# A transformer block on one core: three casts per batch move from GpSimd to ScalarE, with new order tables and a new PSUM plan

## The chip, the core and the metric

The kernel runs on one core of a Trainium2 chip. The core has five engines that run side by side, each with its own in-order queue: TensorE (PE in the profile, its weight loads PEld), VectorE (DVE), ScalarE (ACT), GpSimd (POOL) and SyncE (SP, which here only starts DMAs). They meet at semaphores alone. The metric is the device time of the run in microseconds, lower is better. Matmuls write into PSUM, which has eight banks; DRAM here is the chip's HBM.

## The reference

For x of shape 16 x 256 x 128 the block computes a layer norm, an attention of 16 heads with head size 8, and a three-layer feed-forward net (FFN) with sign weights, and adds both to x:

```
xn   = layernorm(x)
q, k, v = (xn @ w.T * s + b  for w_q, w_k, w_v)      # heads of size 8
attn = softmax(q @ k.T / sqrt(8))                    # per batch and head, 256 x 256
ctx  = attn @ v;  a = ctx @ w_o.T * s_o + b_o
h = relu(s0 * concat(xn, -xn) @ sign(k0)) * 2        # 512
h = relu(s1 * h @ sign(k1)) * 2                      # 512
out = x + a + s2 * h @ sign(k2)                      # 128
```

## The kernel before

All is done batch by batch (16 batches of 256 tokens), head by head. **Attention.** Each head is computed twice on TensorE: the scores for the row maxima (`max_bank`, L965, reduced by VectorE into `neg_max`, L725), and 17 heads later (`EXP_LAG`) the scores again, transposed and with the negated maxima as extra rows (`exp_bank`, L970), from which ScalarE takes the exponentials (`probs`, L566). Both have two PSUM banks, used in turn, so head h waits until head h-2 has been read. To keep the accuracy of float32, q is split into three bf16 parts and k into two f16 parts: ScalarE scales q or k out of PSUM (`qk`, L590 and L608), GpSimd casts the highest part (`cast_q`, `cast_k`), takes the rest, casts the middle part of q (`cast_q_mid`) and takes the last rest. The parts go by DMA to a scratch in DRAM and come back replicated as `q_rows` and `k_rows` (eight loads per batch), three batches deep. The maxima take a like way: GpSimd splits them into three parts, TensorE transposes them (`maxT0`, `maxT1`, L992, one per half of the heads), ScalarE copies them and two DMAs put them into `q_rows`. Context matmuls (L984) come in four groups of eight per batch: `ctx0_0` and `ctx0_1` for the first eight heads, `ctx1_0` and `ctx1_1` for the others. VectorE turns each pair out of PSUM (`turned0`, `turned1`, L733), GpSimd normalises, VectorE turns back, TensorE projects (`o`, L1098), and VectorE adds up the result (`outs`).

**FFN.** Layer 0 (L1030) has two halves, `l0_0` and `l0_1`, the second of which waits for the first; layer 1 (L1057) has four, `l1_0` to `l1_3`; layer 2 (L1089) is `l2`. After layers 0 and 1 ScalarE takes the high part (`r0a`, `r0b`, `r1a`, `r1b`, L619) and VectorE the rest (L752), under the same names in VectorE's table. `xT` is the transpose of the normalised x (L999), `v` the V projection (L1021), `qk_0` and `qk_1` the two halves of the q and k projections (L1009 to L1015).

**What sets the order.** Time is counted in slots, one per head: slot s has the maxima scores of head s and the exponential scores of head s-17, s counting on through all batches (16 per batch). Behind them each engine issues the jobs that its table (`PE_AT`, `ACT_AT`, `DVE_AT`, `POOL_AT`, `SP_AT`, L44 to L52) puts at that slot: job w of batch b stands at slot 16 b + table[w], in batches 0 to 2 and 13 to 15 shifted by a second table (`..._LATER`). Jobs of one slot run in the order of the table. A slot is no time: an engine goes through its list as fast as its semaphores let it, and slots of different engines meet only where one waits for the other. Below, "slot 12" means a slot whose number modulo 16 is 12.

**PSUM.** Four banks hold max and exp scores; the other four (`work0` to `work3`) are shared by the jobs by the table `BANK` (L89). Before a job writes, `take_bank` (L925) waits until what the job before it on that bank left has been read: for `ctx0` and `ctx1` that is VectorE's turn, for the layers 0 and 1 VectorE's rest.

Of the kernel before, what the change touches and what calls it, by code (L numbers as in the profile page):

```python
# [48 lines left out]
POOL_AT = {"q_rest": 30, "split0": 55, "q_mid": 33, "q_lo": 35, "q_hi": 29, "ctxn": 88, "split1": 57, "y": 70, "k_lo": 29,
           "norm": 21, "xT_lo": 24, "k_hi": 25, "xres": 29}  # L50
SP_AT = {"k_store": 21, "q_store": 29, "out": 102, "x": -6, "max1": 58, "rows": 32, "max0": 48}


PE_LATER = {("l1_0", 0): -3, ("l1_0", 15): -1, ("l0_1", 0): -2, ("o", 14): 3, ("l0_0", 0): -2, ("xT", 0): -1, ("xT", 1): -5,
# [3 lines left out]
ACT_LATER = {("r0a", 0): -2, ("r0a", 1): -1, ("max1", 0): -1, ("max1", 15): -1, ("r0b", 0): 3, ("r0b", 13): 2, ("r0b", 15): 1,  # L58
             ("q", 0): 4, ("q", 1): 1, ("q", 2): -1, ("q", 13): -1, ("max0", 0): 1, ("k", 0): -5, ("k", 1): 3, ("k", 13): 2,
             ("r1b", 0): -2, ("r1b", 2): 1, ("r1b", 13): -1, ("v", 15): 4, ("ffn", 14): -1, ("ffn", 15): -1, ("r1a", 0): -3,  # L60
             ("r1a", 2): 1, ("xT", 15): 1}
DVE_LATER = {("back", 13): 1, ("back", 14): 1, ("outs", 0): 1, ("outs", 1): 1, ("outs", 2): -1, ("outs", 15): -2, ("r1b", 1): 1,
             ("r1b", 2): 1, ("r1b", 15): 1, ("stats", 0): -4, ("stats", 1): -1, ("stats", 2): 7, ("stats", 14): -1,
             ("r1a", 2): 1, ("r1a", 13): 1, ("r1a", 15): 1, ("meanvar", 1): 5, ("meanvar", 2): 4, ("meanvar", 13): 1,
             ("turned0", 13): 1, ("turned0", 14): 3, ("turned0", 15): 1, ("rden", 0): -1, ("rden", 1): -1, ("rden", 13): 2,
             ("rden", 14): -3, ("rden", 15): 3, ("turned1", 14): -7}
POOL_LATER = {("q_rest", 0): -4, ("q_rest", 2): 4, ("q_rest", 13): 1, ("q_rest", 14): 4, ("q_rest", 15): 2, ("split0", 0): -4,
              ("split0", 1): -2, ("split0", 2): -3, ("split0", 13): -1, ("split0", 14): -1, ("q_mid", 0): -1, ("q_mid", 2): 1,
# [1124 lines left out]
```

## Time and profile before

| what | before |
|---|---|
| runs of the kernel | 294.85, 295.04, 295.48 us (median 295.04) |
| the profiled execution | 294.85 us |
| its span, first to last instruction | 293.0 us |
| mean granted clock of TensorE | 0.963 of 2.4 GHz |
| busy: TensorE, VectorE, ScalarE, GpSimd | 93%, 84%, 75%, 52% of the span |

Busy time of TensorE counts matmuls whose ends are modelled and overlap, so a TensorE busy throughout can still have small gaps between starts; the distance from one start to the next tells more. In a timeline row "x4" is four instructions merged, and a bracket at its end tells how long the engine was idle before it, and what ended that.

### The profile page before, as it was taken

The page shows a single profiled execution, that of the slowest core. Times are in us where ns is not written, and L with a number is a line of the kernel's source. Part 1 is how long each engine was busy: PE and PEld are TensorE (multiplying, and loading weights), DVE is VectorE, ACT ScalarE, POOL GpSimd, SP SyncE. Part 2 cuts the span into 40 slices and gives each one's busy share as a digit, 9 for nine tenths or more (in the row PEclk, how much of TensorE's full clock was granted, in tenths as well). Part 3 has the DMA queues.
Part 4 walks back from the last instruction along what each step waited for, and adds up shares of the span by engine and source line. Part 5 has one row for each costly group of instructions (what it writes and reads, how often), then busy time and mean ns, then how long its engine had stood idle before and what let it go on. Part 6 is the DMA issues. An engine that isn't in the chain of part 4 may idle for free.

```text
span 293.0 us, 10539 instructions
## 1 busy us (share of the span) xinstructions
PE 273.5 (93%) x3924; PEld 185.3 (63%) x3924; DVE 246.0 (84%) x495; ACT 219.3 (75%) x456; POOL 151.0 (52%) x376
## 2 busy tenths in 40 slices
PE   4659699999999999999999999999999999999893
PEld 4235375757676776767585867677676758675442
DVE  4654969998989899998989898999999898999522
ACT  2431349889888888979888888888897988777880
POOL 6045446464929293746657382927475575421311
PEclk9557989999999999999999999999999999999999
DMA  5032403232323324142413232332424132320001
GB/s 134 28 122 60 144 19 113 62 111 68 100 76 86 112 58 131 51 126 67 127 36 112 80 106 91 97 101 57 130 60 120 42 106 74 107 74 4 22 22 36
DMA packets 27395, 23.95 MB, mean 82 GB/s; under 512 B 4674, under 2 KB 24146, under 8 KB 27346
## 3 DMA queue, kind: packets, MB, share of 16 engines
q1 hardware_dynamic: 27218, 22.89, 26.2%
q8 instruction: 32, 0.52, 0.8%
q10 hardware_dynamic: 128, 0.39, 0.4%
q14 instruction: 17, 0.14, 0.1%
HBM read 15.47 MB, written 7.34 MB: 78 GB/s over the span
## 4 chain that ended last, share of the span: by engine, by line
PE 88%; DVE 6%; ACT 2%; issue 1%; ACTq 1%; DMA 1%; POOL 0%; POOLq 0%
PE work L984 21%; PE work L1057 20%; PE max_bank L965 14%; PE exp_bank L970 9%; PE work L1089 5%; PE work L1030 4%; PE work L1014 3%; PE work L1098 3%; PE work L1021 3%; DVE neg_max L725 2%; PE work L1010 2%; PE work L999 2%; PE work L992 2%; DVE r_lo L752 1%; PE work L1009 1%
## 5 line engine op out<-in xcount | busy, mean ns | idle before, releaser
L725 DVE TENSOR_REDUCE neg_max<-max_bank 128x2 f32<-128x512 f32 x256 | 167.9, 678 | 22.0 <-PE max_bank L965 18.7
L566 ACT ACTIVATE probs<-exp_bank 128x512 f32<-128x512 f32 x256 | 145.4, 597 | 27.2 <-PE exp_bank L970 22.6
L965 PE MATMUL max_bank<-k_rows,q_rows 48*128 48x256 f16 x512 | 88.7, 271 | 1.5 <-DVE neg_max L725 1.3
L970 PE MATMUL exp_bank<-q_rows,k_rows 51*128 51x256 bf16 x512 | 87.6, 271 | 1.3 <-ACT probs L566 1.2
L984 PE MATMUL work<-probs,v_ext 128*32 128x256 f32 x1024 | 65.0, 383 | 0.2
L1057 PE MATMUL work<-r_hi,w 64*128 64x256 f16 x512 | 61.5, 274 | 0.1
L1057 PE MATMUL work<-r_lo,w 64*128 64x256 f16 x512 | 61.2, 273 | 0.0
L965 PEld LDWEIGHTS max_bank<-k_rows,q_rows 48*128 48x128 bf16 x512 | 40.2, 95 | 25.4 <-DVE neg_max L725 13.8
L970 PEld LDWEIGHTS exp_bank<-q_rows,k_rows 51*128 51x128 f16 x512 | 39.5, 94 | 9.5 <-ACT probs L566 3.3
L752 DVE SCALAR_TENSOR_TENSOR r_lo<-work,r_hi 128x512 f16<-128x512 f32 x64 | 43.3, 679 | 1.7 <-ACT r_hi L619 1.7
L619 ACT ACTIVATE r_hi<-work 128x512 f16<-128x512 f32 x64 | 36.9, 603 | 9.5 <-PE work L1057 3.9
L984 PEld LDWEIGHTS work<-probs,v_ext 128*32 128x32 f32 x1024 | 28.7, 109 | 23.9 <-issue 10.2
L446 POOL CAST max_part<-neg_max 128x16 bf16<-128x16 f32 x32 | 6.3, 196 | 48.1 <-DVE neg_max L725 48.1
L1057 PEld LDWEIGHTS work<-r_hi,w 64*128 64x128 f16 x512 | 25.6, 95 | 5.7 <-PE work L1057 0.3
L1057 PEld LDWEIGHTS work<-r_lo,w 64*128 64x128 f16 x512 | 25.8, 96 | 3.3 <-issue 0.3
L401 POOL TENSOR_TENSOR xT_lo<-xT,xT_hi 128x256 f16<-128x256 f32 x15 | 10.1, 671 | 31.8 <-ACT xT_hi L584 31.8
L464 POOL TENSOR_TENSOR ctxn<-turned,rden 128x128 f32<-128x128 f32 x32 | 12.4, 408 | 19.0 <-DVE rden L741 19.0
L733 DVE STREAM_TRANSPOSE turned<-work 128x256 f32<-128x256 f32 x32 | 14.2, 445 | 9.4 <-PE work L984 9.3
L1030 PE MATMUL work<-xT_hi,w 64*128 64x256 f16 x128 | 16.6, 280 | 2.3 <-DVE w L831 1.9
L1089 PE MATMUL work<-w,r_hi 128*128 128x128 f16 x128 | 16.8, 225 | 0.0
L1089 PE MATMUL work<-w,r_lo 128*128 128x128 f16 x128 | 16.8, 225 | 0.0
L1030 PE MATMUL work<-xT_lo,w 64*128 64x256 f16 x128 | 16.4, 278 | 0.0
(105 smaller groups left out, 404.1 us busy)
## 6 DMA issues: line engine op xcount, KB each, us to landing
q_rows<-q_scratch SPq DMA_DIRECT2D x64, 96.0 KB
k_rows<-k_scratch SPq DMA_DIRECT2D x60, 96.0 KB
q_scratch<-q_part SPq DMA_DIRECT2D x16, 192.0 KB, 2.0
xin<-x SPq DMA_DIRECT2D x16, 128.0 KB, 2.2
k_scratch<-k_part SPq DMA_DIRECT2D x16, 128.0 KB, 2.3
out<-outs SPq DMA_DIRECT2D x16, 128.0 KB, 2.6
q_rows<-max_rows SPq DMA_DIRECT2D x64, 6.0 KB
k_rows<-k_scratch ACTq DMA_DIRECT2D x4, 96.0 KB
```

The costliest lines, as they stand in the source:

```text
L464: last = nc.gpsimd.tensor_tensor(ctxn[:, :, half, :, :], both[:, :, :, 0:DH], rden[:, half, :, :].unsqueeze(3).to_broadcast([P, SEQ // TUR ...
L566: nc.scalar.activation(probs[h // HALF][:, h % HALF, :, :].rearrange("p k q -> p (k q)"), exp_bank[h % 2][:, :], ACT.Exp, scale=EXP_SCALE) ...
L619: nc.scalar.activation(dst[:, 2 * k:2 * k + 2, :].rearrange("p m t -> p (m t)"), bank[:, :], ACT.Relu).then_inc(ready, 1)
L725: nc.vector.tensor_reduce(out=neg_max[:, h // HALF, h % HALF // 2, h % 2, :], in_=max_bank[h % 2][:, :].rearrange("p (q k) -> p q k", q=TT ...
L733: nc.vector.transpose(turned[:, half, :, :].rearrange("p b c -> p (b c)"), psum(f"ctx{half}")[:, 0:SEQ]).then_inc(ctx_turned, 1)
L752: nc.vector.scalar_tensor_tensor(out=lo[:, 2 * k:2 * k + 2, :].rearrange("p m t -> p (m t)"), in0=bank[:, :], scalar=0.0, in1=hi[:, 2 * k: ...
L965: last = mm(max_bank[h % 2][:, t * SEQ:(t + 1) * SEQ], q[:, t * P:(t + 1) * P], k, start=True, stop=True)
L970: last = mm(exp_bank[h % 2][:, t * SEQ:(t + 1) * SEQ], k[:, t * P:(t + 1) * P], q, start=True, stop=True)
L984: last = mm(bank[VC * j:VC * (j + 1), 0:SEQ], v[:, first:first + VC], probs[half][:, h, kt, :], start=g == kt == 0, stop=g == 1 and kt == ...
L1030: yield mm(bank[:, m * SEQ:(m + 1) * SEQ], w0[rows, c:c + P], part[b % 3][rows, :], start=first and m == n == 0, stop=not first and n == 1 ...
L1057: yield mm(bank[:, (m % 2) * SEQ:(m % 2 + 1) * SEQ], w1[rows, kk, m * P:(m + 1) * P], part[rows, kk, :], start=first and kk == n == 0, sto ...
L1089: last = mm(bank[:, t * HID:(t + 1) * HID], part[:, kk, t * P:(t + 1) * P], w2[:, kk, :], start=kk == n == 0, stop=kk == FB - 1 and n == 1)
```

## The change

ScalarE now makes the three casts of each batch from 1 to 15 (for batch 0 it did before), right behind the scaling of q and of k, and the middle part of q as a job of its own, `q_mid`. GpSimd loses them. All order tables are new, and so is the table of PSUM banks.

```diff
-PE_AT = {"l1_0": -1, "l0_1": -8, "o": 60, "l0_0": -9, "xT": -20, "ctx0_0": 24, "qk_0": -19, "l1_1": 0, "ctx0_1": 26, "l1_3": 4,
+PE_AT = {"l0_0": -18, "maxT0": 12, "ctx0_0": 28, "ctx1_0": 33, "l1_3": -6, "o": 50, "ctx0_1": 28, "l2": 7, "l0_1": -18,
...
-BANK = {"l0a": 0, "l0b": 3, "l1a": 3, "l1b": 1, "q": 2, "k": 0, "ctx0": 2, "ctx1": 2, "maxT0": 1, "maxT1": 0, "xT": 0, "v": 0,
+BANK = {"l0a": 2, "l0b": 3, "l1a": 0, "l1b": 1, "q": 0, "k": 1, "ctx0": 3, "ctx1": 2, "maxT0": 2, "maxT1": 0, "xT": 3, "v": 2,
         "o": 1, "l2": 3}
...
-        def cast_k(engine, eng, b):
-
-            eng.wait_ge(k_scaled, b + 1)
-            at_least(eng, k_stored[(b - 1) % 2], 16 * ((b - 1) // 2 + 1))
-            engine.tensor_copy(k_part[:, 0, :], qk[:, 1, :]).then_inc(k_hi_ready, 1)
...
                     elif job == "q" and b > 0:
                         scale_q(b)
+                        cut_q_hi(b)
+                    elif job == "q_mid" and b > 0:
+                        cut_q_mid(b)
                     elif job == "k" and b > 0:
                         scale_k(b)
+                        cut_k_hi(b)
```

`cast_q` and `cast_q_mid` go like `cast_k`. The functions `cut_q_hi`, `cut_q_mid` and `cut_k_hi` were there for batch 0; each is one ScalarE copy that waits for the step before it and for the store of the batch before:

```
            def cut_k_hi(b):

                act.wait_ge(k_scaled, b + 1)
                at_least(act, k_stored[(b - 1) % 2], 16 * ((b - 1) // 2 + 1))
                nc.scalar.activation(k_part[:, 0, :], qk[:, 1, :], ACT.Copy).then_inc(k_hi_ready, 1)
```

In every steady batch (3 to 12), TensorE's jobs now stand at slots 0 (`qk_1`), 1 (`ctx1`, both groups), 2 (`o`, `maxT1`), 3 (`xT`, `v`), 4 and 5 (`l1_0`, `l1_1`), 7 (`l2`), 9 and 10 (`l1_2`, `l1_3`), 12 (`maxT0`, `ctx0`, both groups), 14 (`l0_0`, `l0_1`) and 15 (`qk_0`); slots 6, 8, 11 and 13 have scores alone.

**Order on TensorE, around the two context groups of ctx0, mid-kernel.** Before (the last half of layer 0, scores, ctx0; `work2` is bank 2; one group stands here, the second two slots on):

```order
L1030 MATMUL work3<-xT_lo0,w0 128x256
L965 MATMUL max_bank1<-k_rows2,q_rows2 128x256
L970 MATMUL exp_bank0<-q_rows1,k_rows1 128x256
L965 MATMUL max_bank1<-k_rows2,q_rows2 128x256
L970 MATMUL exp_bank0<-q_rows1,k_rows1 128x256
L984 MATMUL work2<-probs0,v_ext1 32x256 x16
```

After (line numbers are 19 lower):

```order
L973 MATMUL work2<-ident16,max_part 128x128
L965 MATMUL work3<-probs0,v_ext0 32x256 x16
L946 MATMUL max_bank1<-k_rows2,q_rows2 128x256
L951 MATMUL exp_bank0<-q_rows1,k_rows1 128x256
L946 MATMUL max_bank1<-k_rows2,q_rows2 128x256
L951 MATMUL exp_bank0<-q_rows1,k_rows1 128x256
L946 MATMUL max_bank0<-k_rows2,q_rows2 128x256
L951 MATMUL exp_bank1<-q_rows1,k_rows1 128x256
L946 MATMUL max_bank0<-k_rows2,q_rows2 128x256
L951 MATMUL exp_bank1<-q_rows1,k_rows1 128x256
L1011 MATMUL work2<-xT_hi1,w0 128x256
L1011 MATMUL work3<-xT_hi1,w0 128x256
```

Layer 0 stood ahead of ctx0 and in other banks; now both groups of ctx0 go into bank 3, and two slots of scores later layer 0 takes banks 2 and 3.

**Order on VectorE, mid-kernel.** Before, from layer 1's first rest (r1a) over turned1, r1b, r0a and the reciprocals to r0b and turned0:

```order
L752 SCALAR_TENSOR_TENSOR r_lo<-work,r_hi 128x512
L725 TENSOR_REDUCE neg_max<-max_bank 128x2
L733 STREAM_TRANSPOSE turned<-work 128x256
L725 TENSOR_REDUCE neg_max<-max_bank 128x2
L752 SCALAR_TENSOR_TENSOR r_lo<-work,r_hi 128x512
L725 TENSOR_REDUCE neg_max<-max_bank 128x2
L752 SCALAR_TENSOR_TENSOR r_lo<-work,r_hi 128x512
L741 RECIPROCAL rden<-turned 128x32
L725 TENSOR_REDUCE neg_max<-max_bank 128x2 x2
L752 SCALAR_TENSOR_TENSOR r_lo<-work,r_hi 128x512
L725 TENSOR_REDUCE neg_max<-max_bank 128x2
L733 STREAM_TRANSPOSE turned<-work 128x256
```

After, from r1a over turned0, r1b, three maxima, r0a and r0b to turned1:

```order
L733 SCALAR_TENSOR_TENSOR r_lo<-work,r_hi 128x512
L714 STREAM_TRANSPOSE turned<-work 128x256
L733 SCALAR_TENSOR_TENSOR r_lo<-work,r_hi 128x512
L706 TENSOR_REDUCE neg_max<-max_bank 128x2 x3
L733 SCALAR_TENSOR_TENSOR r_lo<-work,r_hi 128x512
L706 TENSOR_REDUCE neg_max<-max_bank 128x2
L733 SCALAR_TENSOR_TENSOR r_lo<-work,r_hi 128x512
L706 TENSOR_REDUCE neg_max<-max_bank 128x2
L714 STREAM_TRANSPOSE turned<-work 128x256
```

The turn of ctx0 now stands ahead of r1b, three maxima and r0a, where before it came last of that row.

**Order on ScalarE, around the scalings of k and q, mid-kernel.** Before:

```order
L608 ACTIVATE qk<-work,k_bias,rows_scale 128x256
L566 ACTIVATE probs<-exp_bank 128x512 x2
L590 ACTIVATE qk<-work,k_bias,rows_scale 128x256
L566 ACTIVATE probs<-exp_bank 128x512 x4
L574 ACTIVATE max_rows<-work 48x128
```

After:

```order
L585 ACTIVATE qk<-work,k_bias,rows_scale 128x256
L592 ACTIVATE k_part<-qk 128x256
L543 ACTIVATE probs<-exp_bank 128x512
L567 ACTIVATE qk<-work,k_bias,rows_scale 128x256
L574 ACTIVATE q_part<-qk 128x256
L543 ACTIVATE probs<-exp_bank 128x512
L551 ACTIVATE max_rows<-work 48x128
L543 ACTIVATE probs<-exp_bank 128x512
L579 ACTIVATE q_part<-q_rest 128x256
```

Each scaling has its cast behind it, with one exponential between the pairs, and the middle part of q follows two exponentials later.

## Rows read from the trace of the kernel before

**Rows 1.** The page: busy times, and slices of the span (40).

```profile
PE 273.5 (93%) x3924; PEld 185.3 (63%) x3924; DVE 246.0 (84%) x495; ACT 219.3 (75%) x456; POOL 151.0 (52%) x376
...
PE   4659699999999999999999999999999999999893
...
PEclk9557989999999999999999999999999999999999
```

**Rows 2.** Busy time by window: us, each engine (instructions), clock, DMA share, GB/s.

```profile
130.00:145.90 15.90, 15.90 (x247) 11.12 (x245) 14.79 (x30) 13.48 (x30) 9.47 (x23) 1.00 0.33 99
```

**Rows 3.** The chain that ended last: start us, us, what.

```profile
82.36 0.64 PE work L1098 x4
...
145.94 0.64 PE work L1098 x4
```

**Rows 4.** The instructions of max_bank: least/median/most ns, first and last start.

```profile
L965 PE MATMUL max_bank<-k_rows,q_rows x512: 266/269/418, 25.5 to 273.8; 48*128 48x256 f16 x171
```

**Rows 5.** Timeline of ScalarE in the start-up: start us, us, instruction.

```profile
11.21 0.56 ACT L608 ACTIVATE qk<-work,k_bias,rows_scale 128x256 f32<-128x256 f32 x1 [2.75 <-PE work L1014]
11.81 0.42 ACT L615 ACTIVATE k_part<-qk 128x256 f16<-128x256 f32 x1
12.13 0.55 ACT L590 ACTIVATE qk<-work,k_bias,rows_scale 128x256 f32<-128x256 f32 x1
```

**Rows 6.** Timeline of TensorE over one batch, mid-kernel.

```profile
129.97 0.71 PE L1098 MATMUL work<-w_sb,ctxT 128*128 128x128 f32 x4
130.52 0.38 PE L999 MATMUL work<-ident,xn 128*128 128x128 f32 x2
130.74 0.22 PE L1089 MATMUL work<-w,r_hi 128*128 128x128 f16 x1
...
131.73 0.28 PE L965 MATMUL max_bank<-k_rows,q_rows 48*128 48x256 f16 x1
...
133.17 0.27 PE L965 MATMUL max_bank<-k_rows,q_rows 48*128 48x256 f16 x1
...
137.00 0.23 PE L992 MATMUL work<-ident,max_part 128*128 128x128 bf16 x1
137.17 0.28 PE L965 MATMUL max_bank<-k_rows,q_rows 48*128 48x256 f16 x1
...
138.27 0.27 PE L970 MATMUL exp_bank<-q_rows,k_rows 51*128 51x256 bf16 x1
...
138.50 0.27 PE L970 MATMUL exp_bank<-q_rows,k_rows 51*128 51x256 bf16 x1
...
138.81 1.93 PE L984 MATMUL work<-probs,v_ext 128*32 128x256 f32 x32
140.67 0.28 PE L965 MATMUL max_bank<-k_rows,q_rows 48*128 48x256 f16 x1
...
141.34 0.27 PE L965 MATMUL max_bank<-k_rows,q_rows 48*128 48x256 f16 x1
...
144.73 0.66 PE L1021 MATMUL work<-w_sb,xT 128*128 128x128 f32 x4
145.32 0.28 PE L965 MATMUL max_bank<-k_rows,q_rows 48*128 48x256 f16 x1
```

**Rows 7.** Timeline of VectorE: start-up (first row), and mid-kernel.

```profile
25.97 3.08 DVE L725 TENSOR_REDUCE neg_max<-max_bank 128x2 f32<-128x512 f32 x5 [6.06 <-PE max_bank L965]
...
140.81 0.45 DVE L733 STREAM_TRANSPOSE turned<-work 128x256 f32<-128x256 f32 x1 [0.16 <-PE work L984]
141.18 0.65 DVE L725 TENSOR_REDUCE neg_max<-max_bank 128x2 f32<-128x512 f32 x1
141.76 0.67 DVE L752 SCALAR_TENSOR_TENSOR r_lo<-work,r_hi 128x512 f16<-128x512 f32 x1
142.35 0.67 DVE L725 TENSOR_REDUCE neg_max<-max_bank 128x2 f32<-128x512 f32 x1
```

**Rows 8.** VectorE's maxima by source line: least/median/most ns.

```profile
L725 DVE TENSOR_REDUCE neg_max<-max_bank x256: 626/681/693, 26.0 to 274.1; 128x2 f32<-128x512 f32 x128
```

More of the change, by code:

```diff
@@ L49 @@
[L49 to L54, printed above, removed]
[3 rows of a table removed]
[L58 to L66, printed above, removed]
@@ L83 @@
-FIRST_SLOT = -112
-END_SLOT = BATCH * HEADS + 112
+PE_AT = {"l0_0": -18, "maxT0": 12, "ctx0_0": 28, "ctx1_0": 33, "l1_3": -6, "o": 50, "ctx0_1": 28, "l2": 7, "l0_1": -18,
+         "xT": -29, "l1_1": -11, "qk_0": -17, "maxT1": 18, "l1_0": -12, "v": 3, "ctx1_1": 33, "l1_2": -7, "qk_1": -16}
+ACT_AT = {"max1": 18, "ffn": 9, "r1b": -4, "r1a": -6, "r0b": -17, "xT": -27, "k": -16, "q": -15, "r0a": -18, "max0": 11, "v": 7,
+          "q_mid": -13}
+DVE_AT = {"outs": 50, "r0a": -17, "r1a": -4, "meanvar": -38, "r0b": -16, "back": 42, "stats": -41, "turned0": 28, "r1b": -4,
+          "turned1": 33, "rden": 37}
@@ new lines @@
+POOL_AT = {"xT_lo": 24, "xres": 22, "k_lo": 33, "q_lo": 37, "ctxn": 90, "split1": 64, "q_rest": 35, "y": 64, "norm": 13,
+           "split0": 56}
+SP_AT = {"max0": -3, "rows": -21, "max1": 4, "k_store": -33, "q_store": -26, "x": -63, "out": 46}
+PE_LATER = {("l0_0", 0): -1, ("l0_0", 1): -1, ("l0_0", 2): -1, ("maxT0", 2): -2, ("maxT0", 15): -2, ("ctx0_0", 14): -3,
[5 rows of a table added]
+ACT_LATER = {("ffn", 0): -2, ("ffn", 1): -1, ("ffn", 2): -2, ("ffn", 13): 1, ("ffn", 15): -2, ("r1b", 0): -1, ("r1b", 1): 2,
[3 rows of a table added]
+DVE_LATER = {("outs", 14): 4, ("outs", 15): 7, ("r1a", 0): -1, ("r1a", 2): -1, ("meanvar", 0): 2, ("meanvar", 1): 2,
+             ("meanvar", 2): 11, ("r0b", 0): -1, ("r0b", 15): -1, ("back", 13): 1, ("back", 14): 3, ("back", 15): 7,
+             ("stats", 0): -3, ("stats", 1): -1, ("stats", 2): 12, ("turned0", 13): 4, ("turned0", 14): 4, ("r1b", 0): 1,
+             ("r1b", 1): 1, ("r1b", 14): 1, ("r1b", 15): 1, ("turned1", 15): 1, ("rden", 1): -1, ("rden", 2): -1,
+             ("rden", 13): 4, ("rden", 14): -3}
@@ new lines @@
+SP_LATER = {("max0", 0): 2, ("max0", 1): 1, ("max0", 14): -3, ("max0", 15): 2, ("rows", 0): 4, ("rows", 1): -1,
+            ("rows", 13): -3, ("rows", 15): -2, ("max1", 0): -1, ("max1", 1): -1, ("max1", 2): 2, ("max1", 13): -1,
+            ("k_store", 0): -3, ("k_store", 1): -3, ("k_store", 2): 3, ("k_store", 14): 2, ("q_store", 0): 12,
+            ("q_store", 13): -1, ("q_store", 15): -3, ("x", 0): 1, ("x", 1): -2, ("x", 13): 2, ("x", 15): 1, ("out", 0): -2,
+            ("out", 1): 4, ("out", 13): -2, ("out", 15): 3}
```

41 lines of the change are left out of this document (9 added, 32 removed), and 11 rows, old and new, of tables (ACT_LATER, PE_LATER).

## Prediction

> **What bounds the kernel now.** I read the page's busy shares and slices first: TensorE is busy 93% of the span and shows 9 in every slice from 12% to 92% of it, VectorE is close behind [rows 1]. The window over one batch in mid-kernel tells the same in finer grain: of 15.90 us TensorE is busy in all, VectorE in 14.79, ScalarE in 13.48, GpSimd in 9.47, at a granted clock of 1.00 [rows 2]. In the chain of work that ended last, the output projection returns every 15.89 us: (145.94 - 82.36) / 4 [rows 3]. So in steady state TensorE streams without a wait, 15.89 us a batch, and a new order gains nothing there unless it removes gaps between its kinds of work; what it can do is bring in a wait. VectorE has only 1.1 us to spare in a batch, so any wait that it and TensorE form with each other costs time. The start (up to 25.5 us, where the first score matmuls go) and the end (from 273.8 us, the last for maxima, on) follow other chains [rows 4].
>
> **The casts.** Three casts per batch, for 15 batches, leave GpSimd. It has 6.4 us of idle time in a batch already (15.90 - 9.47), so this alone gains nothing. ScalarE gets them. In the start-up ScalarE already does this pair: the scaling starts at 11.21, its cast at 11.81, the next scaling at 12.13 [rows 5]. So behind a scaling the cast adds 0.32 us, and the scaling holds the engine 0.60 us instead of the 0.45 or so that I estimate for it where nothing waits for its result (a cast of 0.42 is followed after 0.32, so 0.56 less the same 0.10): 2 x 0.47 + 0.32 = 1.3 us a batch. ScalarE's 13.48 busy becomes 14.7 of a batch of 16 us. That is still covered, provided the exponentials, on which TensorE waits two slots later, are not pushed back further than that. I walked ScalarE's new order through a batch and found each exponential done before its buffer is wanted, two of them by under 0.1 us; I cost the casts at nothing and keep a rival for it.
>
> **The order in steady state.** The 16 slots of a batch are now costed from the start times of TensorE's rows [rows 6]. Slot with scores alone: 0.23 (138.27 to 138.50). Slot with a quarter of layer 1: 1.10 (137.17 to 138.27). From a score to the first matmul of a context or 128-row group: 0.31 (138.50 to 138.81). Two context groups: 1.86 (138.81 to 140.67). Output projection 0.55 (129.97 to 130.52), transposes of x 0.22 (to 130.74), layer 2 0.99 (to 131.73), transposed maxima 0.17 (137.00 to 137.17), V 0.59 (144.73 to 145.32). A scores-and-half-of-layer-0 slot is 0.67 (140.67 to 141.34).
> From the start of ctx1 to the start of ctx0 the new order has: 1.86 + slot 2 (0.31 + 0.55 + 0.17) + slot 3 (0.31 + 0.22 + 0.59) + four slots of layer 1 (4.40) + three of scores alone (0.69) + slot 7 (0.31 + 0.99) + slot 12 up to ctx0 (0.31 + 0.12) = 10.83 us. The 0.12 is the transposed maxima running straight into context matmuls, which no row shows; it lies between 0.07, one such matmul after a context group, and the 0.17 before scores, and I take the middle.
> From ctx0 back to ctx1 TensorE alone would need 1.86 + 0.23 + slot 14 (0.23 + 0.44 + 0.44) + 1.44 for the two slots with the q/k projection (131.73 to 133.17) + 0.31 = 4.95, plus a wait inside slot 14: both halves of layer 0 now stand back to back, and the second waits for the first half's last matmul to finish. A matmul of 0.27 [rows 6] plus some 0.06 for the semaphore, against the 0.11 from one pair to the next (0.44 for four), makes that 0.22 (between 0.1 and 0.3). So 5.17, and a batch by TensorE alone is 16.00.
>
> **The wait that is new.** ctx0 and the second half of layer 0 now share PSUM bank 3, with only two score groups between them. Layer 0 must wait until VectorE has turned ctx0 out. VectorE starts that 2.00 us after the first context matmul (138.81 to 140.81) and needs 0.45, so layer 0 can start 2.5 us after ctx0, not 2.32 [rows 6, 7]. What follows is set by VectorE: ctx1 now lies in bank 2 with the first half of layer 0 and waits for the rest r0a, and in VectorE's queue there stand, after the turn, r1b, three maxima, then r0a. Spacing by its rows: turn to next 0.37, r_lo to maxima 0.59, maxima to maxima 0.60 ((3.08 - 0.68) / 4), maxima to r_lo 0.58, and r_lo itself 0.68 [rows 7]. So 2.00 + 0.37 + 3 x 0.60 + 0.58 + 0.68 + 0.05 for the semaphore = 5.48 us from ctx0 to ctx1, against TensorE's 5.17. The batch becomes 10.83 + 5.48 = 16.31 us, +0.42 on 15.89. What waits behind is TensorE itself, first at layer 0, then at ctx1. The pattern ctx0(b) then layer 0(b+3) occurs for b = 0 to 12: 13 x 0.42 = +5.4 us. VectorE has idle time elsewhere in the batch (16.31 - 14.8), but not on this stretch.
>
> **Start and end.** Before the first scores the kernel now does all four quarters of layer 1 (two before) and layer 0 of batch 1, and leaves the q/k projection of batch 1 for later. By 25.5 us, where the granted clock leaves its lower level of 1.2 GHz [rows 1], l1_0, x of batch 1, l1_1 and most of l1_2 fit; left are about 0.1, l1_3 with 0.22 + 0.87, layer 0 with 0.44 + 0.22 + 0.44, so the first scores come 2.3 us later. That work is then missing from the next slots, where TensorE partly idled for VectorE; of 2.3 us I let 1.0 remain (range 0 to 2.3). At the end, layer 1 of batch 15 is done before slot 236 instead of in slots 236 to 244. Slots 236 to 255 take 16.9 us now (256.9, from the output projection at 82.36 and the period, to 273.8). TensorE's new sum there is 13.8 (six context groups 6.5, nineteen scores 4.4, the rest 2.9), VectorE's 14.1, and each waits somewhat for the other: I take 15.3, so -1.6 (range 0 to -3.1). Behind slot 255 the same exponentials, context groups and output projections remain.
>
> **The sum:** +5.4 + 1.0 - 1.6 = +4.8 us on the profiled execution, 294.85 (span 293.0 and 1.85 around it), which lies 0.19 under the median 295.04: 299.7 us.
>
> **A rule weighed.** VectorE's maxima take 626/681/693 ns (least, median, most) over 256, with GpSimd busy some 60% of the time beside them [rows 2, 8]: the longest lies 12 ns over the median, so nothing in them looks held up by GpSimd, and my sum gives the lighter GpSimd no credit on VectorE. The Trainium skill, Perfetto Trace Analysis, Optimizing Scalar/DVE Operations, says that the two engines share an SBUF read port, so that work moved between them might not help; casts moved off both would by that rule free VectorE, and the sum would be that of rival F instead of 299.7.
>
> **Rivals.** (B) ScalarE becomes late. For it: 1.3 us more work, exponentials now behind a scaling and its cast; against: ScalarE keeps 1.6 us of idle time in a batch of 16.3. If one exponential per batch holds TensorE 0.3 us: 13 x 0.3 more, 303.6.
> (C) The bank waits are hidden: VectorE reaches the turn and r0a before TensorE needs them. It decides whether ctx0 to ctx1 takes 5.17 rather than 5.48. Then 13 x 0.11 = 1.4, +1.0 - 1.6: 295.7.
> (D) Not slower: as C, and the FFN work that was moved forward is absorbed in the start where TensorE idled (0 instead of +1.0), while the last slots give all that TensorE saves (-3.1). 1.4 - 3.1 = -1.7: 293.1. It decides at slots 236 to 255: under 14 us there, it holds. For it: TensorE has idle time between 25 and 40 us; against: VectorE's 14.1 there.
> (E) The rows of q and k come late. The q projection is now 16 slots ahead of its use and was 18; its q_mid waits in ScalarE's queue and then the store and eight loads in SP's. My walk leaves 2 us. If not, 0.5 us a batch more: 306.
> (F) VectorE's instructions get shorter, since GpSimd works less beside them. At most the 55 ns from median to least for each of three casts, 0.17 us a batch, and VectorE is what I expect to be waited for: 299.7 - 13 x 0.17 = 297.5. Against it stands the narrow spread [rows 8].
>
> **How the numbers follow.** Forecast 0.56 (its own range 296.5 to 303, from 0.37 to 0.50 a batch and the two bounds of start and end), B 0.14, C 0.10, D 0.12, E 0.04, F 0.04. The range 295.0 to 304.5 leaves out D and E and the thin ends. A measurement of this kernel can tell about 0.2% from no change, that is 0.6 us. Slower: forecast, B, E, F and half of C, 0.83. Same: the other part of C, 0.05. Faster: 0.12.
>
> **What would show it.** Right: output projections 16.3 us apart; TensorE idle before layer 0 with VectorE's turn as releaser, and before ctx1 with r_lo; VectorE back to back from the turn to r0a; no idle time of TensorE that ScalarE or a DMA ends. Wrong: a period at or under 15.9; the first scores before 27 us; idle time of TensorE ended by probs (B) or by q_rows (E).

## The result, and the profile after

| | before | after |
|---|---|---|
| median of the timed runs | 294.95 us (294.41 to 295.48, 4 runs) | 304.17 us (302.47 to 306.15, 4 runs) |
| ratio after / before | | 1.032, 95% interval 1.027 to 1.037 |
| the profiled execution (its span) | 294.85 us (293.0) | 306.29 us (304.3) |

The change makes the kernel 9.2 us slower, where 4.8 was forecast. The profiled execution lies 2.1 us over the median, and the account below is made against that execution. It isn't like every other: over all executions on record the kernel before takes 293.98 to 298.63 us (medians of 11 from 295.94 to 296.83 beside the later runs), and the kernel after 302.26 to 309.31 us (21 executions, median 305.05).

The page of the kernel after (against [rows 1]): busy times, TensorE by slice, its granted clock by slice.

```profile
PE 279.4 (92%) x3924; PEld 184.0 (60%) x3924; DVE 247.0 (81%) x495; ACT 232.8 (77%) x501; POOL 136.2 (45%) x331
...
PE   5568989999999999999999999999999999979884
...
PEclk9659999999999999999999999999999999986999
```

ScalarE has gained 13.5 us of work and GpSimd lost 14.8: those are the casts. In the middle TensorE shows 9 throughout, as before. New is a hole near the end, with a lower clock beside it.

**Steady state.** The chain that ended last, kernel after (against [rows 3]): the output projections.

```profile
141.04 0.64 PE work L1079 x4
...
157.53 0.64 PE work L1079 x4
```

The period is 16.49 to 16.50 us, against 15.89 before and 16.31 forecast. Where it goes shows in the timeline of TensorE from ctx0 to ctx1 of one batch (against [rows 6]):

```profile
149.70 1.93 PE L965 MATMUL work<-probs,v_ext 128*32 128x256 f32 x32
151.57 0.28 PE L946 MATMUL max_bank<-k_rows,q_rows 48*128 48x256 f16 x1
...
151.92 0.27 PE L946 MATMUL max_bank<-k_rows,q_rows 48*128 48x256 f16 x1
152.30 0.29 PE L1011 MATMUL work<-xT_hi,w 64*128 64x256 f16 x2
...
152.63 0.29 PE L1011 MATMUL work<-xT_lo,w 64*128 64x256 f16 x2
152.97 0.28 PE L1011 MATMUL work<-xT_hi,w 64*128 64x256 f16 x2
...
154.97 0.27 PE L951 MATMUL exp_bank<-q_rows,k_rows 51*128 51x256 bf16 x1
155.27 1.94 PE L965 MATMUL work<-probs,v_ext 128*32 128x256 f32 x32
```

From the last score at 151.92 to layer 0 it is 0.38 us where 0.11 is the normal step: 0.27 of wait. Between the two halves of layer 0 it is 0.34, so 0.23 of wait. And the same stretch on VectorE (against [rows 7]): the turn, r1b, three maxima, r0a.

```profile
151.71 0.45 DVE L714 STREAM_TRANSPOSE turned<-work 128x256 f32<-128x256 f32 x1 [0.39 <-PE work L965]
152.08 0.65 DVE L733 SCALAR_TENSOR_TENSOR r_lo<-work,r_hi 128x512 f16<-128x512 f32 x1
152.65 1.88 DVE L706 TENSOR_REDUCE neg_max<-max_bank 128x2 f32<-128x512 f32 x3
154.45 0.68 DVE L733 SCALAR_TENSOR_TENSOR r_lo<-work,r_hi 128x512 f16<-128x512 f32 x1
```

VectorE is back to back from the turn to r0a, and r0a ends at 155.13, 0.14 us before ctx1 starts. So the turn releases layer 0 (it ends at 152.16, layer 0 starts at 152.30; run 9 tests that). Before ctx1 no wait shows: it starts 0.30 us behind the last score (154.97), and the step there was 0.31 in the kernel before, where [rows 6] have no wait. From ctx0 to ctx1 it is 5.57 us, against 5.48 forecast. Around the rest of the batch it is 10.93, against 10.83.

**The end.** The starts of the 256 maxima of VectorE and of the 256 exponentials of ScalarE give a clock of the program's own, in slots. In steady state these distances repeat to 0.02 us between kernels with the same tables, so stretches of different kernels can be compared. In us:

```
stretch                          before   after   after - before
start of maxima 0 to 28           26.49    25.09    (see the start, below)
slot 28, from the span's start    52.46    52.5       0.0
slot 28 to 220                   189.79   196.4      +6.6
slot 220 to 236                   15.60    16.32     +0.7
slot 236 to 255                   16.29    20.13     +3.8
slot 255 to last exponential      11.16    11.27     +0.1
```

Of the difference of 11.3 us all but 0.1 is in two places: the period, and slots 236 to 255. The latter by window (us, busy time of TensorE, its loads, VectorE, ScalarE, GpSimd, granted clock, DMA share, GB/s):

```profile
266.00:268.00 2.00, 2.00 (x32) 0.90 (x34) 2.00 (x4) 1.39 (x4) 0.00 (x0) 1.00 0.43 123
268.00:270.00 2.00, 0.84 (x16) 0.26 (x8) 0.94 (x2) 0.77 (x2) 0.77 (x4) 1.00 0.28 82
270.00:272.00 2.00, 1.31 (x24) 0.73 (x24) 1.38 (x3) 1.08 (x2) 0.07 (x1) 1.00 0.00 0
272.00:274.00 2.00, 2.00 (x17) 1.08 (x9) 1.38 (x3) 0.60 (x1) 0.00 (x0) 0.56 0.00 0
274.00:276.00 2.00, 1.62 (x14) 0.60 (x12) 1.74 (x3) 1.36 (x3) 0.00 (x0) 0.50 0.01 3
```

From 268.9 to 270.2 TensorE, VectorE and ScalarE all stand idle, and from 272 the granted clock is at its lower level, 1.2 GHz, for some 7 us. What they waited for is in the chain that ended last:

```profile
263.48 0.68 SPq L328
264.21 0.65 SPq L328
264.90 0.65 SPq L328
265.60 4.55 DMA q_rows<-q_scratch
270.19 0.28 PE max_bank L946
```

These are the q rows of batch 15: the last load lands 4.55 us after its issue, and slot 240, the first of that batch, starts behind it.

Not every execution seems to have that fall of the clock. At half clock for 7 of 304 us it takes 0.011 off the mean granted clock. Of the 21 executions, five have a mean clock of 0.964 to 0.966 and take 305.05 to 306.29 us (the profiled one is among them), and six have 0.974 or 0.975 and take 302.26 to 303.73 us; likewise four have 0.988 or 0.989 with 306.10 to 306.80 us, and three 0.997 or 0.998 with 304.33 to 304.66 us. That fits a fall at the end in about half of them. Only the profiled execution has a trace, so this is an inference.

### The profile page after: what moved, and what is told of

It is laid out like the page before. It is cut to its first block, busy times and chain, and to the rows that moved or that the text cites. A ratio compares the mean times of both kernels' runs of the same rounds, so it can differ in the third digit from the quotient of the medians.

```text
span 304.3 us, 10539 instructions
## 1 busy us (share of the span) xinstructions
PE 279.4 (92%) x3924; PEld 184.0 (60%) x3924; DVE 247.0 (81%) x495; ACT 232.8 (77%) x501; POOL 136.2 (45%) x331
## 4 chain that ended last, share of the span: by engine, by line
PE 82%; ACT 4%; DVE 4%; issue 3%; DMA 2%; SPq 2%; POOL 1%; ACTq 1%; POOLq 0%
PE work L965 19%; PE work L1038 18%; PE max_bank L946 12%; PE exp_bank L951 8%; PE work L1011 6%; PE work L1070 5%; PE work L1079 3%; PE work L995 3%; PE work L1002 2%; ACT probs L543 2%; PE work L980 2%; PE work L991 2%; DMA q_rows<-q_scratch 1%; DVE neg_max L706 1%; PE work L973 1%
## 5 line engine op out<-in xcount | busy, mean ns | idle before, releaser
L965 PE MATMUL work<-probs,v_ext 128*32 128x256 f32 x1024 | 62.9, 382 | 1.0 <-ACT probs L543 0.5
L946 PEld LDWEIGHTS max_bank<-k_rows,q_rows 48*128 48x128 bf16 x512 | 39.0, 95 | 33.6 <-DVE neg_max L706 12.9
L596 ACT ACTIVATE r_hi<-work 128x512 f16<-128x512 f32 x64 | 37.7, 596 | 19.3 <-PE work L1038 8.8
L965 PEld LDWEIGHTS work<-probs,v_ext 128*32 128x32 f32 x1024 | 32.1, 109 | 21.0 <-issue 5.4
L951 PEld LDWEIGHTS exp_bank<-q_rows,k_rows 51*128 51x128 f16 x512 | 37.7, 95 | 7.6 <-ACT probs L543 3.8
```

Source lines behind the costliest of these rows:

```text
L596: nc.scalar.activation(dst[:, 2 * k:2 * k + 2, :].rearrange("p m t -> p (m t)"), bank[:, :], ACT.Relu).then_inc(ready, 1)
L946: last = mm(max_bank[h % 2][:, t * SEQ:(t + 1) * SEQ], q[:, t * P:(t + 1) * P], k, start=True, stop=True)
L951: last = mm(exp_bank[h % 2][:, t * SEQ:(t + 1) * SEQ], k[:, t * P:(t + 1) * P], q, start=True, stop=True)
L965: last = mm(bank[VC * j:VC * (j + 1), 0:SEQ], v[:, first:first + VC], probs[half][:, h, kt, :], start=g == kt == 0, stop=g == 1 and kt == ...
```

## The experiments

The maxima and exponentials give each run's stretch from slot 220 to the last exponential: 43.05 us before, 47.72 after. With the period it tells more than the median, in which the start is mixed in.

**1. The casts alone.** The kernel before, its tables and banks unchanged, with the casts on ScalarE:

```diff
                     elif job == "q" and b > 0:
                         scale_q(b)
+                        cut_q_hi(b)
+                    elif job == "q_mid" and b > 0:
+                        cut_q_mid(b)
                     elif job == "k" and b > 0:
                         scale_k(b)
+                        cut_k_hi(b)
```

> The kernel before with the three casts of each batch on ScalarE and nothing else moved. My theory (the casts are hidden, the order of work costs the time): 294.9 us within 0.6, output projections 15.9 us apart, no idle time of TensorE ended by probs beyond that of before. Rival (ScalarE becomes late and holds TensorE): 0.3 us or more a batch, 299 us or more, with idle time of TensorE ended by probs.

302.76 us (301.99 to 303.48), ratio 1.023 (1.020 to 1.027); period 16.32. The rival won: in the old order the casts cost 0.43 us a batch. Timeline of ScalarE in this run:

```profile
153.00 0.58 ACT L583 ACTIVATE qk<-work,k_bias,rows_scale 128x256 f32<-128x256 f32 x1
153.60 0.42 ACT L590 ACTIVATE k_part<-qk 128x256 f16<-128x256 f32 x1
153.93 1.06 ACT L541 ACTIVATE probs<-exp_bank 128x512 f32<-128x512 f32 x2
```

And at the same place in the kernel before:

```profile
149.41 0.58 ACT L608 ACTIVATE qk<-work,k_bias,rows_scale 128x256 f32<-128x256 f32 x1
149.86 1.35 ACT L566 ACTIVATE probs<-exp_bank 128x512 f32<-128x512 f32 x2
```

From the scaling to the exponential behind it: 0.45 before, 0.93 with the cast between (0.60 + 0.33). The exponential of slot 1 comes 0.5 us later, and the maxima of slot 3, whose score group waits for it, 0.35 later; 0.08 more is lost at slot 7.

**2. The tables alone.** The kernel after, with the casts back on GpSimd right ahead of the subtractions:

> The changed kernel with the three casts back on GpSimd, each right ahead of the subtraction that reads it; tables and banks are those of the change. My theory: output projections 16.5 us apart and 303 to 306 us, as the changed kernel; the casts wait for nothing new, but the rows of the last batch may come up to 1 us later still. Rival (the casts on ScalarE cost 0.2 us a batch of what the change lost): a period of 16.3 and 301 us or less.

304.76 us (302.25 to 308.49), ratio 1.029 (1.024 to 1.034). The output projections:

```profile
157.38 0.64 PE work L1095 x4
...
173.88 0.64 PE work L1095 x4
```

The period is 16.50 with the casts or without, and the maxima of a steady batch stand at the same distances to 0.02 us. So in the steady state of the new order the casts on ScalarE are free and the tables alone cost the 0.61 us. The two halves of the change don't add up: 0.43 a batch and 0.61 a batch apart, 0.61 together. The rows of batch 15 came in time here (slot 236 to 240: 3.97 us, against 5.39 after), so with them on ScalarE the casts take part in the lateness at the end; the expectation had it the other way round. The clock fell all the same, at 282.4 us, and from slot 220 on it takes 46.56 us, 1.2 less than after.

**3. The casts apart from the scalings**, in the old order (`"k_hi": -14, "q_hi": -13, "q_mid": -11` as jobs of their own in ScalarE's table):

> The kernel before with the casts on ScalarE, but each cast some slots behind its scaling (k two to four slots, q three) instead of right behind it. With the casts right behind the scalings this order had a period of 16.3 us, since two exponentials of each batch came 0.5 us later and TensorE waited 0.35 and 0.07 us for them. Theory (what costs is the place in ScalarE's queue: 0.15 us of wait for the scaling and 0.32 us of cast ahead of an exponential that TensorE wants): a period of 15.9 to 16.0 us and 295 to 297 us. Rival (ScalarE has too little time left in that order wherever the casts stand): 16.2 us or more a batch, 300 us or more.

301.59 us (300.06 to 302.79), ratio 1.017 (1.013 to 1.021); period 16.09, and slot 3 is back at its old distance. So 0.23 of the 0.43 was the place. The other 0.2 is lost at slot 7, ahead of which two exponentials are still 0.3 and 0.4 us late. The expectation missed in both: the period was to be 15.9 to 16.0, and the time 295 to 297 us. Of the time, 1.1 us are lost between slots 28 and 32, once.

**4. Without the k rows of batch 15:**

```diff
                     elif job == "rows" and b > 0:
-                        load_k(sp, b)
+                        if b < BATCH - 1:
+                            load_k(sp, b)
                         load_q(sp, b)
```

TensorE's wait for the rows is shortened with them, and the scores of batch 15 then use the k rows of batch 12, so that its output is another.

> The changed kernel without the four loads of k rows of batch 15 (the scores of that batch then use the k rows of batch 12, so this part of the output is another). The loads of q rows are then issued some 3.3 us earlier. My theory (TensorE's idle time near 268 us, waiting for q rows, and the fall of its granted clock behind it make the end long): no idle time ended by q rows there, granted clock 1.0 through 270 to 285 us, and 4 to 6 us less than the changed kernel's profile: 298 to 301 us. Rival (the slots 236 to 255 are long in themselves, by their order): under 1.5 us less.

304.92 us (302.37 to 306.67), ratio 1.028 (1.023 to 1.034): no gain. The theory's 298 to 301 us missed. The rival's number came true, but not its reason, since slots 236 to 255 do get shorter. The windows of this run tell why:

```profile
270.00:272.00 2.00, 1.51 (x26) 0.63 (x24) 1.62 (x3) 1.09 (x2) 0.83 (x4) 1.00 0.03 8
...
280.00:282.00 2.00, 1.24 (x22) 0.50 (x16) 1.83 (x5) 1.45 (x4) 0.00 (x0) 1.00 0.03 6
282.00:284.00 2.00, 1.58 (x10) 0.44 (x10) 1.46 (x3) 1.76 (x4) 0.61 (x3) 0.81 0.00 0
284.00:286.00 2.00, 2.00 (x14) 1.19 (x17) 0.00 (x0) 1.11 (x3) 0.22 (x1) 0.50 0.00 0
```

The wait for the q rows is gone, and slots 236 to 255 take 16.17 us, 3.96 less than after. But the clock falls all the same, 11 us later, and the stretch behind slot 255 takes 13.94 instead of 11.27. From slot 220 to the last exponential 46.44: 1.3 us are won of 4.7. The price of the low clock can be read here: slots 240 to 255 take 12.20 us at 1.00 and 14.74 in the kernel after, where it lies on them, so 2.5 us. The next run, where the rows are late but the clock stays up, has 12.20 there too.

**5. TensorE kept busy in the wait** (16 transposes into a score bank while it waits for the rows of batch 15):

> The changed kernel with 16 transposes of 128x128 (some 1.8 us of TensorE work whose result nobody reads) put in the place where TensorE waits for the rows of batch 15. The rows come no earlier. Theory (the wait itself costs 2 us or so, and the fall of the granted clock behind it some 3 us more): the clock stays at 1.0 behind the wait and the time is 2 to 4 us less than the changed kernel's, 300 to 302 us. Rival (the clock falls there for another reason, or its fall costs nothing since VectorE sets the pace): no change within 1 us.

305.69 us (305.58 to 306.93), ratio 1.034 (1.030 to 1.037). The clock stays at 1.00 behind the wait, as expected, and falls at 285.6 instead, for half as long; slot 236 to 240 grows by 0.47. From slot 220 on 47.05: 0.7 us won, where 2 to 4 were expected.

**6. Rows in time and fill.** The k rows of batch 15 go over GpSimd's queue, and slots without other work get transposes that nobody reads:

```diff
+FILL, FILL_SLOTS = 3, (*range(245, 258), *range(269, 273))
...
                 scores(s)
+                if s in FILL_SLOTS and not due(PE_AT, PE_LATER, s):
+                    pe.wait_ge(out_ready, 13 if s < 258 else 14)
+                    for _ in range(FILL):
+                        nc.tensor.transpose(work[1][:, 0:P], ident[:, :], ident[:, :])
```

> The changed kernel with the k rows of batch 15 loaded over GpSimd's queue, so that the q rows of that batch are issued some 3 us earlier, and with three transposes (0.33 us of TensorE work that nobody reads) behind the scores of each slot from 245 to 257 and 269 to 272 that has no other work. Theory (two costs at the end: rows that come late, and TensorE work that is too thin behind slot 240, so that the granted clock falls for 7 us wherever the thin part is; this is why taking the rows' wait away alone gained nothing): granted clock 1.0 from slot 220 to the last context group, and 3 to 4.5 us less than the changed kernel from slot 220 to the end. Rival (the clock falls whatever TensorE does there, or its fall costs nothing): less than 1.5 us.

306.70 us (303.99 to 307.48), ratio 1.034 (1.029 to 1.038). The clock stays at 1.00 to the end of the contexts, but from slot 220 on it takes 47.0 us, as the rival has it: the fill itself costs 1.6 us in slots 236 to 255. So the same with one transpose per slot, in slots 245 to 257 alone:

> The run with fill matmuls and k rows over GpSimd's queue, with one transpose (0.11 us) instead of three behind the scores of the slots from 245 to 257 that have no other work, and none later. With three the clock stayed at 1.0, but the fill itself lengthened slots 236 to 255 by 1.6 us and the slots behind 268 by 0.8. Theory: one is enough to keep the clock and costs 0.3 us at most: 44 us from slot 220 to the last exponential, 3 to 4 us less than the changed kernel's. Rival (one is too little): the clock falls for some 7 us and the stretch takes 46 us or more.

303.61 us (302.99 to 304.26), ratio 1.026 (1.023 to 1.029). Windows:

```profile
270.00:272.00 2.00, 1.51 (x28) 0.65 (x24) 1.74 (x4) 1.16 (x3) 0.83 (x4) 1.00 0.09 28
...
274.00:276.00 2.00, 1.58 (x15) 0.94 (x17) 1.73 (x4) 1.87 (x5) 0.00 (x0) 1.00 0.03 6
...
284.00:286.00 2.00, 2.00 (x19) 1.09 (x18) 0.29 (x1) 1.86 (x4) 0.82 (x4) 1.00 0.00 0
```

The clock stays at 1.00 and the stretch takes 44.49: 3.2 us less than after. The terms fit: 1.4 for the rows and 2.5 for the clock, less 0.5 that the fill costs in slots 236 to 255. That accounts for the end of the profiled execution. Its rest over the kernel before is 1.4 us, of which 0.7 are the longer period. In the median only 0.6 us show, 1.9 by the ratios. Of the six executions of this run three have a mean clock of 0.974 or 0.975 (302.99 to 303.33 us) and three 0.997 (303.90 to 304.26 us), none the lower values that half of the executions of after have. Where after has these same clocks it takes 302.26 to 303.73 and 304.33 to 304.66 us. So what the run gains seems to be that the fall stays away; the 1.4 us of the rows can't be seen there, and why stays open.

**7. Layer 1 of batch 15 put back** to slots 236 to 240, k rows over GpSimd:

> The changed kernel with layer 1 of batch 15 moved from slots 228 to 234 to slots 236 to 240 (the kernel before had it in 238 to 244), its relus and rests behind it, and the k rows of batch 15 over GpSimd's queue so that the rows are in time. Theory (the granted clock falls near the end because TensorE has too little work behind slot 240 once layer 1 is done early): with some of it back the fall vanishes or comes later than 290 us, and from slot 220 to the last exponential it takes 43 to 45 us (47.7 in the changed kernel, 46.5 with the rows in time, 43.05 in the kernel before). Rival (the clock falls for a reason that layer 1 has no part in): a fall of 7 us again before 290 us and 46 us or more.

308.92 us (306.79 to 311.46), ratio 1.044 (1.039 to 1.049). From slot 220 on 52.7 where 43 to 45 was expected, and the clock fell three times before the end. Behind slot 228 the slots without layer 1 pass faster, TensorE waits for VectorE at 260 to 262 (busy 0.86 of 2 us), the clock falls there, and the four quarters then run at the lower level. Whether the old place of layer 1 is what spared the kernel before the fall stays open: this edit moved the thin stretch, it didn't remove it.

**8. ctx0 a slot earlier.** To take away the wait before layer 0:

```diff
-PE_AT = {... "maxT0": 12, "ctx0_0": 28, ... "ctx0_1": 28,
+PE_AT = {... "maxT0": 11, "ctx0_0": 27, ... "ctx0_1": 27,
-DVE_AT = {"outs": 50, "r0a": -17, "r1a": -4, ... "r0b": -16, ... "turned0": 28, "r1b": -4,
+DVE_AT = {"outs": 50, "r0a": -18, "r1a": -4, ... "r0b": -17, ... "turned0": 27, "r1b": -4,
```

> The changed kernel with both groups of ctx0 and the transposed maxima ahead of them one slot earlier, and with VectorE's turn, r0a and r0b one slot earlier too. Three score groups then stand between ctx0 and layer 0. My theory (the wait of layer 0 for the turn of ctx0 costs 0.27 us a batch, and VectorE's chain from the turn to r0a, three maxima long as before, takes 5.48 us from ctx0 to ctx1): the wait goes, ctx0 to ctx1 takes 5.5 us, ctx1 to ctx0 0.23 to 0.4 less than 10.93; period 16.1 to 16.2 us, 4 to 5 us less than the changed kernel in all. Rival (the 0.27 us is not a wait for the bank but what TensorE needs to go from scores to layer 0, or VectorE takes the lost time itself): a period of 16.4 us or more.

326.44 us (324.47 to 328.70), ratio 1.100 (1.095 to 1.105). Far off. Timeline of VectorE:

```profile
162.57 0.45 DVE L714 STREAM_TRANSPOSE turned<-work 128x256 f32<-128x256 f32 x1 [1.37 <-PE work L965]
162.94 0.65 DVE L706 TENSOR_REDUCE neg_max<-max_bank 128x2 f32<-128x512 f32 x1
163.52 1.27 DVE L733 SCALAR_TENSOR_TENSOR r_lo<-work,r_hi 128x512 f16<-128x512 f32 x2
164.72 1.27 DVE L706 TENSOR_REDUCE neg_max<-max_bank 128x2 f32<-128x512 f32 x2
165.91 0.68 DVE L733 SCALAR_TENSOR_TENSOR r_lo<-work,r_hi 128x512 f16<-128x512 f32 x1
```

Moving the turn ahead had also moved it past r1a. VectorE waits 1.37 us for the context with r1a ready behind it, and then two rests stand between the turn and the maxima. TensorE's part outside behaves as forecast (ctx1 to ctx0 10.71, 0.22 less), but ctx0 to ctx1 takes 6.99 instead of 5.57. The batch pays for what stands in VectorE's queue there, but through the maxima: TensorE waits three times for one (0.60, 0.29 and 0.19 us), while r0a (165.91 in the timeline) ends at 166.59 and ctx1 starts only at 167.56. A second kernel had the halves of layer 0 apart as well:

> As the run with ctx0 a slot earlier, and from batch 3 on the first half of layer 0 a slot earlier than the second, so that a score group stands between them. My theory: the wait of the second half for the first one's last matmul (0.23 us) goes from TensorE's own time, but VectorE's chain of 5.48 us between ctx0 and ctx1 then holds TensorE, so the period falls by no more than 0.1 us against the other run. Rival (TensorE alone sets the pace there): 0.2 us a batch less than the other run, 2.5 us in all.

326.26 us (324.29 to 328.03), ratio 1.101 (1.097 to 1.106): the same to 0.02 us in every slot of a steady batch. TensorE's wait of 0.23 inside layer 0 is worth nothing while VectorE's queue is longer; what it costs in the kernel after, no run shows by itself. Then the mend, r1a ahead of the turn (`"r1a": -5`):

> As the run with ctx0 a slot earlier (which was 22 us slower than the changed kernel), with one mend: VectorE's r1a now stands ahead of the turn of ctx0, as it did in the changed kernel; in the first version it had come to stand behind it, so that two rests and four maxima lay between the turn and ctx1 where the changed kernel has one rest and three maxima. Theory (VectorE's queue from the turn to r0a sets ctx0 to ctx1): 5.5 us from ctx0 to ctx1 again, no wait before layer 0, period 16.1 to 16.2 us, 4 to 5 us less than the changed kernel. Rival (the earlier turn costs something else, a wait of the half's context for its exponentials or of layer 0): a period of 16.4 us or more.

326.84 us (325.63 to 327.74), ratio 1.104 (1.101 to 1.108), ctx0 to ctx1 6.92. The mend took r1a out of the way and another wait stood ready. ScalarE and VectorE:

```profile
161.54 0.60 ACT L543 ACTIVATE probs<-exp_bank 128x512 f32<-128x512 f32 x1 [1.37 <-PE exp_bank L951]
162.04 0.59 ACT L596 ACTIVATE r_hi<-work 128x512 f16<-128x512 f32 x1
```

```profile
162.66 0.69 DVE L733 SCALAR_TENSOR_TENSOR r_lo<-work,r_hi 128x512 f16<-128x512 f32 x1 [0.41 <-ACT r_hi L596]
```

The exponential of slot 12 now comes behind the context on TensorE; ScalarE's part of r1b stands behind that exponential, idle for 1.37 us, and VectorE waits for it.

**9. r1a and r1b ahead of the turn, banks exchanged**, on top of the fill run:

```diff
-PE: "l1_2": -7, "l1_3": -6;  ACT: "r1a": -6, "r1b": -4;  DVE: "r1a": -4, "r1b": -4;  BANK: "l0b": 3, "k": 1
+PE: "l1_2": -8, "l1_3": -7;  ACT: "r1a": -7, "r1b": -5;  DVE: "r1a": -5, "r1b": -5;  BANK: "l0b": 1, "k": 3
```

> The run with one transpose per slot of fill and the k rows over GpSimd's queue, and on top of it: the last two quarters of layer 1 one slot earlier, VectorE's r1a and r1b with them, so that both stand ahead of the turn of ctx0 (r1b stood behind it); and the banks of k and of the second half of layer 0 exchanged (k into 3, l0b into 1), so that layer 0 waits for r1b and no longer for the turn. Theory (of the 0.61 us a batch that the change adds, 0.27 are the wait before layer 0, 0.23 the second half of layer 0 waiting for the first, and the rest r1b in VectorE's queue between turn and ctx1): the wait before layer 0 is gone, ctx0 to ctx1 takes 5.2 to 5.35 us instead of 5.57, ctx1 to ctx0 stays at 10.93, period 16.15 to 16.3; 3 to 4 us less than the run without these edits, and still 2 to 4 us over the kernel before. Rival (TensorE's own work sets 5.57): a period of 16.45 or more.

321.66 us (320.42 to 323.92), ratio 1.086 (1.080 to 1.093). The stretch it aimed at did as expected, by TensorE's timeline:

```profile
163.83 1.93 PE L977 MATMUL work<-probs,v_ext 128*32 128x256 f32 x32
...
166.06 0.27 PE L958 MATMUL max_bank<-k_rows,q_rows 48*128 48x256 f16 x1
...
166.17 0.27 PE L1023 MATMUL work<-xT_hi,w 64*128 64x256 f16 x2
...
169.13 1.94 PE L977 MATMUL work<-probs,v_ext 128*32 128x256 f32 x32
```

From score to layer 0 it is 0.11 us, no wait, and ctx0 to ctx1 5.30 instead of 5.57. The rest of the batch grew by a whole microsecond, though (ctx1 at 151.91 to ctx0 at 163.83: 11.92, against 10.93), and the start grew too: slot 28 comes at 62.42 us, 8.7 later than in the run before these edits. In the batch ScalarE's order is the place:

```profile
161.75 0.47 ACT L638 ACTIVATE ffn<-work,ffn_scale 128x256 f32<-128x256 f32 x1
162.11 0.60 ACT L606 ACTIVATE r_hi<-work 128x512 f16<-128x512 f32 x1
162.60 1.08 ACT L553 ACTIVATE probs<-exp_bank 128x512 f32<-128x512 f32 x2
```

The first high part of layer 1 now runs ahead of an exponential for which TensorE waits (the next score group starts at 163.34, 0.82 us idle, ended by probs).

No version beat the kernel before; fill1 is the best of those with the new tables.

## Why the prediction was right, and where it was wrong

- **Steady state: right on the wait before layer 0, short in size, wrong on ctx1.** Forecast +0.42 a batch, measured +0.61. Two waits of TensorE stand where they were put, before layer 0 (0.27; 0.19 forecast) and inside it (0.23; 0.22 forecast), and VectorE is back to back from turn to r0a. The wait before ctx1, from which the forecast took its 5.48 us, isn't there: I said that VectorE holds TensorE by 0.3 us up to r0a. VectorE's chain is as long as I summed it (r0a ends at 155.13, 5.43 us behind the start of ctx0 at 149.70, and 0.05 more makes 5.48), but TensorE's own is longer. Run 9 takes the wait before layer 0 away, and ctx0 to ctx1 falls from 5.57 to 5.30, by just that wait. So TensorE alone needs 5.30, not 5.17, with the wait 5.57, and the wait before layer 0 is all that VectorE costs it. Of the 0.19 that is missing, 0.10 lies in ctx1 to ctx0, which was summed from rows of the old order, and 0.09 in ctx0 to ctx1.
- **The casts cost nothing: right in steady state, for a reason that I had only half.** Run 2 shows it to 0.01 us a batch. At the end they take part in the late rows, and run 2 is 1.2 us shorter from slot 220 on. But the same casts cost 0.43 a batch in the old order (run 1). I had walked the new order; the margin is a property of that order, and I had taken ScalarE's idle time in a batch, 2.4 us before, for cover in itself when I expected run 1 to cost nothing.
- **The start: open in size, wrong in a row.** I forecast +1.0 that remains. The profiled execution shows 0.0 at slot 28 and run 4, with the same tables, +0.99. A difference stands in the q/k projection of batch 0, by TensorE's timeline: before, after, and run 4.

```profile
8.61 0.76 PE L1009 MATMUL work<-xT,w_sb 64*128 64x256 f32 x1 [0.84 <-ACT xT_hi L584]
```

```profile
8.17 0.48 PE L990 MATMUL work<-xT,w_sb 64*128 64x256 f32 x1 [0.47 <-ACT xT L560]
```

```profile
8.42 0.79 PE L991 MATMUL work<-xT,w_sb 64*128 64x256 f32 x1 [0.47 <-ACT xT L561]
```

  In the profiled execution of after this projection still ran at the higher level of the clock (0.48 against 0.76 us a matmul). But the start scatters by more than the term: the seven profiles with these tables and no other change ahead of slot 28 but the place of the casts (after, the runs 2, 4, 5 and 7, both fill runs) reach slot 28 at 50.80 to 53.73 us, which is 1.7 less to 1.3 more than the 52.46 of the one profile of before. So the 1.0 is neither shown nor refuted. The first scores are the row that missed: they were to come at 27.8 and not before 27, and came at 25.9, in the other six at 24.0 to 27.1. The forecast had the clock's return at 25.5; in the profile of after it shows at 23.07, where two matmuls of layer 1 take 0.27 us and the two before them, at 22.86, 0.38. How much of the miss is the clock and how much work that was costed too dear stays open.
- **The end: the step that failed.** Forecast -1.6 for slots 236 to 255, measured +3.8. Three errors. First, its base: I derived 16.9 us for that stretch before, where the maxima say 16.3, and a new 15.3 where it takes 16.17 when nothing is late (runs 2 and 4); so next to nothing was to be won there. VectorE is busy 1.6 to 2.0 of every 2 us in that stretch of run 4, which fits that it sets the pace, but no run tests it. Second, rival E, with a chance of 0.04: the q rows of batch 15 were late. I walked the rows in mid-kernel, found 2 us of margin, and didn't walk batch 15, whose slots before 240 come faster, with no layer 0 and no projection of a batch 16 in them; I had no landing time of a row load in it, which is 4.55 us. That costs 1.4. Third, what no rival had: the granted clock falls behind TensorE's idle time there, for 2.5 us. Run 5, with TensorE kept busy in the wait, has no fall at that place. The fill1 run of run 6 takes both away and wins 3.2. All this is the profiled execution; by their mean clocks about half of the others have no such fall.
- **The rivals.** B: in the whole trace the weight loads of exponential scores wait 3.8 us for probs, against 3.3 before, and the period is the same without the casts (run 2), so ScalarE isn't late. C and D needed VectorE to be early, and the wait before layer 0 says that it wasn't; D also wanted slots 236 to 255 under 14 us, and they take 16.17 at the least. E came true, though in batch 15 alone. F: the maxima take 651/680/693 ns after, against 626/681/693 [rows 8]: unchanged in the median, with GpSimd 15 us lighter, and VectorE's 495 instructions are busy 247.0 us against 246.0. So taking casts off GpSimd gave VectorE nothing. The Trainium skill, Perfetto Trace Analysis, Optimizing Scalar/DVE Operations, says that VectorE and GpSimd share an SBUF read port, so that work moved between those two might not help. No run here moves work between them, and nothing in VectorE's times shows the port.
- The sum by the measured terms, on the profiled execution: 6.6 + 0.7 for the period up to slot 236, 0.0 for the start, 3.8 for the end, 0.1 behind it, 11.2 of 11.3. Against the forecast's 5.4, 1.0 and -1.6 only the period is near. The median of 304.17 lies 0.3 us inside the stated range, with the end out by 5.4 us in the profile: that it does is luck.

## What to carry to other kernels

Whether moved work is hidden is a property of the order it is put into: check the instruction right behind it and who waits for that, since the same three casts cost 0.43 us a batch in one order and nothing in the other. A margin found in mid-kernel has to be walked again for the last batch, where the slots ahead of it are lighter and the loads are not. And where a wait is taken away and the time stays, look whether the clock fell somewhere else: behind an idle stretch near the end the clock fell in the profile, which cost 2.5 us on top of the wait, and with one transpose more in each otherwise empty slot none of that run's executions showed a sign of it. Last, one profile is one execution: look at the time and the mean clock of the others before a term is called the kernel's.

## What was not expected of the hardware

- The granted clock fell to its lower level with TensorE by no means idle: in run 4 it was busy 1.24 of the 2 us from 280 to 282, the fall came in the next window (busy 1.58, granted clock 0.81), and in the windows from 270 to 280 it was busy 1.5 to 2.0. No gap between its matmuls from 262 to the fall is longer than 0.6 us. With one more transpose in the slots without other work (fill1) it didn't fall.
- The page's clock row of run 4 shows 9 in every slice of the start, while its matmuls there take 0.79 and 0.63 us as at the lower level. For the start the durations have to be read, not that row.
- Transposed maxima straight into context matmuls take 0.16 us (166.04 to 166.20 in the timeline after), at the upper end of the 0.07 to 0.17 of the prediction. Where a score group goes over to a context group, it takes 0.30 us (154.97 to 155.27) against 0.11 from pair to pair. The Trainium skill, TensorEngine Tiling (Array Packing), Key Properties, says that changing the tiling mode drains TensorE. The trace agrees with that, though no run sets the drain apart from other causes.
- The maxima of the steady batches repeat to 0.02 us between kernels whose tables are the same, though other work is taken in or out elsewhere (the exponentials don't: with the casts moved, single ones come 0.5 us later and the order makes it up). It makes stretches comparable where times of single executions, which scatter by 4 us, are not.
